# Smaller first and last transfers, a store in quarters, and inner tiles and ranks moved by a slot, in a linear-attention block with three routed linear layers

**Trace summary.** One profiled execution on the slowest core, in us unless ns is written; L12 is line 12 of the kernel. 1 busy time (PEld: TensorE's weight loads), 2 busy tenths in 40 slices (PEclk: granted clock), 3 DMA queues, 4 the chain that ended last, 5 costly groups with the idle time before them and its releaser, 6 DMA issues.

```text
span 1332.0 us, 18691 instructions
## 1 busy us (share of the span) xinstructions
PE 1249.2 (94%) x5412; PEld 812.8 (61%) x5412; DVE 595.3 (45%) x1549; ACT 462.0 (35%) x819; POOL 449.7 (34%) x451
## 2 busy tenths in 40 slices
PE   4999999998999999999999997999889999999992
PEld 2445457887544444444455554544779988888882
DVE  6455333558463663223144443464356671113323
ACT  2333441331322222334244444533345532223322
POOL 3000011111322223433443435432567625444430
PEclk9999999999899999999999999999999999999997
DMA  6212255450895449796699999988899956475535
GB/s 216 99 75 118 94 228 199 158 220 17 303 354 192 177 169 327 272 362 245 248 409 408 419 386 372 331 329 284 306 387 371 356 219 189 148 283 170 177 141 201
DMA packets 95603, 331.67 MB, mean 249 GB/s; under 512 B 13824, under 2 KB 27008, under 8 KB 86048
## 3 DMA queue, kind: packets, MB, share of 16 engines
q0 software_dynamic: 38880, 132.28, 28.7%
q1 hardware_dynamic: 25664, 101.41, 20.5%
q10 hardware_dynamic: 30976, 96.90, 18.3%
HBM read 200.65 MB, written 129.89 MB: 248 GB/s over the span
## 4 chain that ended last, share of the span: by engine, by line
PE 78%; DMA 12%; DVE 4%; POOL 2%; issue 2%; ACT 1%; ACTq 0%; DVEq 0%; POOLq 0%; SPq 0%
PE bank L1308 46%; DMA sorted<-arena 8%; PE bank L1282 6%; PE bank L1128 4%; PE bank L1122 4%; PE bank L1194 3%; PE bank L1326 3%; PE bank L1183 2%; DMA arena<-sorted,pos_up 2%; PE bank L1180 2%; PE bank L1150 2%; PE bank L1319 2%; PE bank L1116 1%; PE bank L1103 1%; PE bank L1211 1%
## 5 line engine op out<-in xcount | busy, mean ns | idle before, releaser
L1308 PE MATMUL bank<-arena 128*128 x2272 | 782.5, 490 | 7.6 <-ACT arena L967 5.5
L1308 PEld LDWEIGHTS bank<-arena 128*128 128x128 f32 x2272 | 417.0, 192 | 234.1 <-issue 208.0
L1852 DVE COPY arena<-bank 128x512 f32<-128x512 f32 x142 | 98.0, 690 | 286.4 <-PE bank L1308 185.5
L723 POOL DMA_INDIRECT arena<-x_d,ids x142 | 138.2, 973 | 219.7 <-PE bank L1282 153.0
L988 ACT ACTIVATE arena<-bank 128x512 f32<-128x512 f32 x142 | 84.7, 597 | 334.2 <-PE bank L1308 238.8
L1282 PEld LDWEIGHTS bank<-ident,arena 128*128 128x128 f32 x852 | 105.1, 145 | 64.5 <-issue 56.5
L1282 PE MATMUL bank<-ident,arena 128*128 128x128 f32 x852 | 130.4, 276 | 7.2 <-DMA arena<-x_d,ids 5.3
L967 ACT ACTIVATE arena<-bank 128x256 f32<-128x256 f32 (+1 forms) x213 | 96.5, 453 | 67.8 <-PE bank L1282 66.7
L1936 DVE COPY arena<-bank 128x512 f32<-128x512 f32 x65 | 44.8, 691 | 149.3 <-PE bank L1282 148.6
L782 POOL DMA_INDIRECT y_d<-arena,slots x71 | 71.8, 1011 | 116.7 <-ACT arena L982 110.3
L717 POOL DMA_INDIRECT arena<-inter_d,ids x71 | 71.5, 1007 | 60.4 <-issue 19.2
(11 more groups left out here) (239 smaller groups left out, 1243.8 us busy)
## 6 DMA issues: line engine op xcount, KB each, us to landing
sorted<-arena ACTq DMA_DIRECT2D x142, 512.0 KB, 5.7
arena<-in_w_gate SPq DMA_DIRECT2D x16, 1024.0 KB, 8.8
arena<-in_w_up SPq DMA_DIRECT2D x16, 1024.0 KB, 8.7
inter_d<-arena ACTq DMA_DIRECT2D x32, 512.0 KB, 7.3
gate_d<-arena SPq DMA_DIRECT2D x8, 1024.0 KB, 3.9
v_d<-arena SPq DMA_DIRECT2D x8, 1024.0 KB, 3.9
arena<-gate_d SPq DMA_DIRECT2D x8, 1024.0 KB, 4.8
arena<-v_d SPq DMA_DIRECT2D x8, 1024.0 KB, 6.8
```

The lines of the kernel that those rows point to most:

```text
L723: pool.indirect_dma_start(rows_in[b], None, x2_d[0:known, :], indexed(ids[r][:, s:s + 1]))\
L1308: ins = pe.matmul(bank[4 + 2 * (g % 2) + h][:, 0:w], rows_t[g % 2][:, k * P:(k + 1) * P], w_sb_all[:, ds(slab * SLAB + (k * width + h * w) ...
L1852: dve.tensor_copy(y_s[g % Y_SLOTS][:, 512:1024], bank[5 + 2 * (g % 2)][:, :])\
```

**Old kernel.**

| what | value |
|---|---|
| time, median of 3 runs | 1331.24 us (1328.79 to 1331.95) |
| the profiled execution's own time | 1333.78 us |
| its span | 1332.0 us |
| TensorE busy | 1249.2 us (94%) |
| VectorE / ScalarE / GpSimd busy | 595.3 / 462.0 / 449.7 us |
| mean busy share of the DMA engines, 470 to 900 us | 0.87 |
| TensorE's waits for others in the list of waits, the largest | 15.6 us once (start), 12.5 us in 3, 5.5 us in 4, 5.3 us in 2, 4.6 us once |

**Reference program.**

```python
x = x + attn(layernorm(x))          # attn norms its input once more
x = x + ffn(layernorm(x))

# attn: normed [4096,256] -> hid = silu(normed @ W_h + b_h) -> v, gate [4096,512] each
#       qk = silu(normed @ W_qk + b_qk), four affine heads of it
#       attn = relu(quad_q @ quad_k.T / 64 + bias) ** 2     within groups of 64
#       out = (attn @ v + lin_q @ (lin_k.T @ v / n)) * gate
#       return out @ W_out + b_out + x

def _moe_linear(x, router_w, expert_w):            # K = 2 of 8 experts
    logits = x @ router_w.T
    vals, idx = jax.lax.top_k(logits, K)
    probs = jax.nn.softmax(vals, axis=-1)
    combine = jnp.einsum('tk,tke->te', probs, one_hot(idx))
    return sum(combine[:, e:e + 1] * (x @ expert_w[e].T) for e in range(8))

g, u = _moe_linear(xt, router_gate, w_gate), _moe_linear(xt, router_up, w_up)   # 256 -> 1024
d = _moe_linear(silu(g) * u, router_down, w_down)                                # 1024 -> 256
```

**Patch.** Eight things differ. (1) The first input transfer is split into four and four tiles, with statistics for four tiles at a time; the other input chunks are sent after the constants have landed. (2) ScalarE waits first only for the two norm constants. (3) In the first macro the bias table and the statistics of the second chunk come later in VectorE's order. (4) The last macro's normed input is made ahead, in a buffer of its own, and VectorE finishes the first gate routing's table before the last two additions. (5) The 4 MB store of the layer's input (`x1_d`) is cut in four, each piece and each early load of an up slab released by a product count. (6) The second eight early gate gathers start at slot 116 instead of 113. (7) The last 16 inner tiles sit in slots 3 to 18 of the third matrix instead of 2 to 17; the ranks of its second routing are computed amid the product of slot 19 instead of behind that of slot 18, and the four table sums are placed behind slots 21 and 22 and amid slots 22 and 23, instead of amid and behind 21 and 22. (8) The output is read and stored in 8 chunks of two tiles for each half instead of 4 of four.

```diff
-CHUNKS = 4
+CHUNKS = 8
+CHUNK = HT // CHUNKS
-EARLY_H.update({113 + 3 * n: HELD_H + n for n in range(HELD_H)})
+EARLY_H.update({116 + 3 * n: HELD_H + n for n in range(HELD_H)})
-INNER_DOWN = {2 + t: HT + t for t in range(HT)}
+INNER_DOWN = {3 + t: HT + t for t in range(HT)}
-WHOLE_DOWN = range(20, 26)
+WHOLE_DOWN = range(21, 26)
...
 # SyncE
-            load_x(0)
+            sp.dma_start(x_sb[:, 0:SUB, :], x_v[:, 0:SUB, :]).then_inc(first_x.sem, 16)
+            sp.dma_start(x_sb[:, SUB:8, :], x_v[:, SUB:8, :]).then_inc(chunk_loaded[0].sem, 16)
             sp.dma_start(buckets, bucket_in).then_inc(buckets_loaded.sem, 16)
+            sp.wait_ge(consts_loaded.sem, 16 * CONSTS)
             for c in range(1, 4):
                 load_x(c)
...
+            words = T * D // HELD
             for e in range(HELD):
+                sp.wait_ge(y_mm.sem, 2 + 8 * e)
                 load_slab(SPARE_SLAB + e, e, w_up)
                 expert_landed(landed)
                 landed += 1
-            sp.dma_start(x1_d[:, :], x_flat).then_inc(x1_stored.sem, 16)
+                sp.wait_ge(y_mm.sem, 6 + 8 * e)
+                sp.dma_start(x1_d[:, e * words:(e + 1) * words], x_flat[:, e * words:(e + 1) * words])\
+                    .then_inc(x1_stored.sem, 16)
...
 # ScalarE
-            act.wait_ge(first_loaded.sem, 16 * FIRST_CONSTS)
-            act.wait_ge(consts_loaded.sem, 16 * CONSTS)
+            act.wait_ge(norm_loaded.sem, 16 * NORM_CONSTS)
...
+            xn_out(M - 1, xn_last, xl_ready)
...
-            x2_root(M - 2)
             turned(0)
+            x2_root(M - 2)
...
 # TensorE, slots of the third matrix
-                if s in (21, 22):
-                    product(g, lambda: add_to_table(DOWN_B, 2 * (s - 21), 7, 0))
+                if s == 19:
+                    product(g, lambda: ranks(DOWN_B, 5, 0))
+                elif s in (22, 23):
+                    product(g, lambda: add_to_table(DOWN_B, 2 * (s - 22) + 1, 7, 0))
                 else:
                     beside(g, s, INNER_DOWN, 5)
-                if s == 18:
-                    ranks(DOWN_B, 5, 0)
-                if s == 20:
+                if s == 21:
                     open_table(DOWN_B, 7, 0)
-                if s == 21:
-                    add_to_table(DOWN_B, 1, 7, 0)
-                if s == 22:
-                    add_to_table(DOWN_B, 3, 7, 0)
+                if s in (21, 22):
+                    add_to_table(DOWN_B, 2 * (s - 21), 7, 0)
...
 # VectorE
+            dve.wait_ge(first_x.sem, 16)
+            chunk_stats(0, SUB)
+            centred(xh, 0, rstd12).then_inc(xh_ready.sem, 1)
             dve.wait_ge(chunk_loaded[0].sem, chunk_loaded[0].landed(0))
-            chunk_stats(0)
-            centred(xh, 0, rstd12).then_inc(xh_ready.sem, 1)
+            chunk_stats(1, SUB)
...
-                if bias is not None:
-                    bias()
-                if next_chunk is not None:
+                if next_chunk is not None and bias is None:
                     chunk_stats(next_chunk)
...
                 dve.tensor_copy(link_n.rearrange("p s q -> p (s q)"), bank[7][:, :]).then_inc(linkn_ready.sem, 1)
+                if bias is not None:
+                    bias()
...
                 dve.tensor_tensor(lin_kv, lin_kv, bank[7][:, :], ALU.add).then_inc(kv_used.sem, 1)
-
-            for c in range(1, 4):
+                if bias is not None:
+                    dve.wait_ge(chunk_loaded[1].sem, chunk_loaded[1].landed(0))
+                    chunk_stats(next_chunk)
+
+            first_pass(0, False, 1, bias_table)
+            for c in range(2, 4):
                 dve.wait_ge(chunk_loaded[c].sem, chunk_loaded[c].landed(0))
-            first_pass(0, False, 1, bias_table)
...
-            projected_half(M - 1, 1, 0)
-            experts(GATE_A)
             one_hots(GATE_A, 2)
             one_hots(GATE_A, 3)
-            projected_half(M - 1, 1, 1)
             close_table(GATE_A, 3, 0)
+            experts(GATE_A)
+            projected_half(M - 1, xn_last, 0, xb_last, xb_last.after(0))
+            projected_half(M - 1, xn_last, 1)
...
-                if s == 18:
+                if s == 19:
                     take_ranks(DOWN_B, 5, 0)
```

More of the change, by code:

```diff
@@ L364, in block_kernel @@
         y_s.append(cut(INNER))
+        xn_last = y_s[2].rearrange("p (s d) -> p s d", s=SUB)
         class OneHots:
@@ L390, in first_rows @@
             return first_of[odd_turn(t) % 2 if late_odd(t) else 0]
-        out_in = [in8[:, c * 2 * INNER:(c + 1) * 2 * INNER].rearrange("p (t k d) -> p t k d", k=2, d=D)
+        out_in = [in8[:, c * INNER:(c + 1) * INNER].rearrange("p (t k d) -> p t k d", k=2, d=D)
                   for c in range(CHUNKS)]
@@ L397, in block_kernel @@
         first_loaded, consts_loaded, later_loaded = sig("first_loaded"), sig("consts_loaded"), sig("later_loaded")
-        consts_made = sig("consts_made")
+        norm_loaded = sig("norm_loaded")
+        consts_made, first_x = sig("consts_made"), sig("first_x")
         buckets_loaded, bucket_oh, emb_chosen = sig("buckets_loaded"), sig("bucket_oh"), sig("emb_chosen")
@@ L416, in block_kernel @@
         xn_ready, xb_ready = sig("xn_ready"), sig("xb_ready")
+        xl_ready, xb_last = sig("xl_ready"), sig("xb_last")
         root4_asked, root4_made, rstd4_made = sig("root4_asked"), sig("root4_made"), sig("rstd4_made")
@@ L449, in block_kernel @@
         out_stored = sig("out_stored")
+        out_loaded = [sig(f"out_loaded{c}") for c in range(CHUNKS)]
         def give(eng, *signals):
@@ L471, in block_kernel @@
         AHEAD_DOWN = 4
-        FIRST_CONSTS, CONSTS, LATER_CONSTS = 4, 6, 5
+        NORM_CONSTS, FIRST_CONSTS, CONSTS, LATER_CONSTS = 2, 2, 6, 5
         block = ctx.enter_context(nc.Block())
@@ L614, in take_products @@
                     sp.dma_start(out_in[c].rearrange("p t k d -> p t (k d)"),
-                                 rows.rearrange("(t p k) d -> p t (k d)", p=P, k=2)).then_inc(chunk_loaded[c].sem, 16)
+                                 rows.rearrange("(t p k) d -> p t (k d)", p=P, k=2)).then_inc(out_loaded[c].sem, 16)
             def put_out(part):
@@ L696, in _, with add_bias @@
             pool.wait_ge(later_loaded.sem, 16 * LATER_CONSTS)
-            with pool.Fori(0, M // 2) as it:
+            def add_bias(xn, added):
+                alone(pool)
+                pool.tensor_tensor(xn, xn, bo_row.unsqueeze(1).to_broadcast([P, SUB, D]), ALU.add)\
+                    .then_inc(added.sem, 1)
+            for b in range(2):
+                pool.wait_ge(xn_ready.sem, xn_ready.after(b))
+                add_bias(xn_s[b], xb_ready)
+            pool.wait_ge(xl_ready.sem, xl_ready.after(0))
+            add_bias(xn_last, xb_last)
+            with pool.Fori(1, M // 2 - 1) as it:
                 for b in range(2):
                     pool.wait_ge(xn_ready.sem, xn_ready.after(it * 2 + b))
-                    alone(pool)
-                    pool.tensor_tensor(xn_s[b], xn_s[b], bo_row.unsqueeze(1).to_broadcast([P, SUB, D]), ALU.add)\
-                        .then_inc(xb_ready.sem, 1)
+                    add_bias(xn_s[b], xb_ready)
+            pool.wait_ge(xn_ready.sem, xn_ready.after(M - 2))
+            add_bias(xn_s[0], xb_ready)
             def indexed(column):
@@ L729, in gather_gate_early @@
                 if n == 0:
-                    pool.wait_ge(x1_stored.sem, 16)
+                    pool.wait_ge(x1_stored.sem, 16 * HELD)
                     pool.wait_ge(x2_ready.sem, x2_ready.after(M - 1))
@@ L865, in load @@
                 act.dma_start(dst, src).then_inc(loaded.sem, 16)
-            load(g_col[:, :], ln_g, first_loaded)
-            load(b_col[:, :], ln_b, first_loaded)
+            load(g_col[:, :], ln_g, norm_loaded)
+            load(b_col[:, :], ln_b, norm_loaded)
             load(wqk_sb, w_qk.rearrange("(k p) n -> p k n", p=P), first_loaded)
@@ L894, in two_macros @@
                     act.wait_ge(link_ready.sem, link_ready.room(m))
+                    act.wait_ge(consts_loaded.sem, 16 * CONSTS)
                     act.activation(qk_t, bank[2][:, :], ACT.Silu, bias=bqk_col[:, :]).then_inc(qkt_ready.sem, 1)
@@ L916, in x_tile, with xn_out @@
                 return x_sb[:, ds(t, 1), :].rearrange("p a d -> p (a d)")
-            def xn_out(m, b):
+            def xn_out(m, xn, ready):
                 for s in range(SUB):
                     t = m * SUB + s
-                    ins = act.activation(xn_s[b][:, s, :], x_tile(t), ACT.Identity, bias=shift[:, ds(t, 1)],
+                    ins = act.activation(xn[:, s, :], x_tile(t), ACT.Identity, bias=shift[:, ds(t, 1)],
                                          scale=gain[:, ds(t, 1)])
-                ins.then_inc(xn_ready.sem, 1)
+                ins.then_inc(ready.sem, 1)
             def x2_root(m):
@@ L949, in _ @@
             act.wait_ge(shift_made.sem, shift_made.after(0))
-            xn_out(0, 0)
-            xn_out(1, 1)
```

(67 more changed lines are left out.)

**Effect.** Run time went down by 1.4%.

| | median | runs |
|---|---|---|
| before | 1331.60 us | 1328.79 to 1333.33, 4 runs |
| after | 1311.83 us | 1310.67 to 1316.08, 4 runs |
| ratio after / before | 0.9859 | 95% interval 0.9831 to 0.9887 |

The change makes the kernel 19.8 us faster, 1.4%. The profiled execution of after took 1312.24 us, with a span of 1310.5 us, 21.5 us less than before's. TensorE is busy for almost the same time, 1246.5 us against 1249.2 us: nearly all that was won is time in which it stood still. (The busy time of a matmul already holds part of a slow clock, so a restart at the lower clock shows in the length of the first rows behind a stop.)

What follows compares the result with a forecast made beforehand. TensorE is busy 1249 of 1332 us, so only its stops and slow restarts can be won. Terms 3 + 4.5 + 1.5 + 4.5 + 5 + 4.5 - 2.7 + 2, some 22 us, less 1, give 1310 us; range 1301 to 1321.

Steps and rivals of the forecast that it cites:

- stops that move: Whole kernel: 1 us dropped from the summed gain for stops that move elsewhere.
- Start: First transposes about 3 us earlier; second statistics behind the value biases remove the 2.56 us stop at 35.81 and restart: 4.5 us.
- statistics of four tiles and half the first transfer bring the transposes 3 us earlier: Kernel start: statistics of four tiles instead of eight and half the first transfer bring first transposes about 3 us earlier.
- First routing: Into the first expert products: two 0.68 us additions and the table of experts no longer precede the row table: 1.5 us.
- Store in quarters: Layer input store: the 2.78 us stop at 407.25 comes while one 4 MB store holds up product stores; with restart 4.5 us.
- Later gate gathers: From slot 116: the worst stop, 8.78 us at 833.80, waits for gathers sharing queues with them; about half goes, 5 us.
- Inner tiles of the third matrix one slot later: Third matrix: removes the stop of 3.10 us at 954.33 and its restart, 4.5 us.
- the late ranks of its second routing: Third matrix: ranks about 3 us later; row gathers of slots 25 and 26, already late at 1107.39, as much later: +2.7 us.
- Output in smaller chunks: End: with chunks half as large, scaling starts about 1.5 us before 1316.68 and the last store is smaller: 2 us.
- The rival of the forecast: Where DMA engines are 87% busy, transfers collide anew, inner tiles wait longer; with late routing eats all: 1336 us; slower 0.02.

**Why the prediction was right, and where it was not.**

The forecast was 1310 us, within 1301 to 1321 us, faster with 0.94; measured were 1311.83 us, so the sum came out within 2 us. It was a sum of eight terms, less 1 us for stops that move. Their total held better than some of the terms did, and that is in part luck: the gate gathers brought 1 us more than forecast, the inner tiles with the late ranks 1 to 2 us less, the start, the store and the output some 1 us less each.

The main cause of the gain is that TensorE stands still for less time in four places, and that the end behind the last product is shorter. Two of the five parts carry most of it. (1) The start: with its parts alone in the kernel before, the kernel took 1323.79 us against 1330.21 us, 6.4 us less. (2) The second eight gate gathers three slots later: that one constant alone made it 1324.26 us, 6.0 us less, and put back in the new kernel it cost 5.9 us. (3) The divided store gives some 3.6 us (put back whole, 1315.41 us against 1311.83 us, with overlapping runs; 3.2 us in the mean of traces). (4) At the first routing the traces show 1 to 3 us. (5) From the last product's copy to the end it is 1.2 us less. The first routing and the output had no run of their own. Together that is 18 to 20 us of the 19.8 us, each part known to some 2 us.

Start, forecast 3 + 4.5 us: the trace has 3.65 us at the first transposes and 7.7 us at the second macro, so the size was right in the trace; the timed difference of the start alone was 6.4 us. But the step "statistics of four tiles and half the first transfer bring the transposes 3 us earlier" does not stand as a term by itself. With VectorE's old order put back beside the early start, TensorE waited 7.20 us for the value biases instead of 2.56 us, the second macro started 0.4 us later than in the kernel before, and the kernel took 1319.7 us. VectorE's chain, not TensorE's, set when the biases came, and that chain ended no earlier: four small instructions in it took 5.89 us beside a large instruction of GpSimd, against 2.18 us in the kernel before, where VectorE had come to them 2.7 us later, after standing 3.60 us for the rest of the input. So in this kernel the early start is worth nothing without the new order. The two terms stand or fall together.

First routing, forecast 1.5 us: 2.4 us in one trace (10.1 us of lead at the first product, 7.7 us of them from the start). The kernel with the old inner slots has the same code there and a lead of 8.6 us, and the one with the start alone in the kernel before has 7.1 us. So it is between 1 and 3 us, and TensorE's stop of 1.56 us for the first row table is gone. That fits the forecast; no run changed this part alone.

Store in quarters, forecast 4.5 us: the cause is right. With the store whole ScalarE stood 7.37 to 9.28 us for a product store and TensorE for ScalarE; in quarters both stops are gone. Whether the division or the release between products does it was not separated. The size was read from one profile. Four profiles with the store whole had stops of 2.78, 2.54, 2.06 and 0.87 us, and only the first two a restart at the lower clock; the timed difference is 3.6 us.

Later gate gathers, forecast 5 us from half of an 8.78 us stop: the first term that missed. The whole stop went, 10.7 us with its restart between the two kernels that differ in this alone. Of that some 2 us were lost by the end of the up products and some 5 us in the first slots of the third matrix, which the forecast did not have. The net of 6 us hides both. The forecast gave shared queues as the reason. They are the smaller part: in the kernel before GpSimd stood for 14.19 us in front of the first of these gathers, by the code for the store of the last gate product, and the gathers of inner tile 13 stood behind it in the same stream; with the gathers put back in the new kernel, those of tile 13 went out 6.4 us later and were used 8.4 us later. Moving the gathers three slots later moves the point at which the third matrix may begin to gather, as its first row gather waits until the last of them is used: with a kernel that was 22.7 us ahead by then, it was only 11.4 us ahead, and TensorE stopped there 2.75 us for rows.

Inner tiles of the third matrix one slot later, forecast 4.5 us, with 2.7 us against it for the late ranks of its second routing: the second term that missed. With the old slots back the kernel took 1311.76 us, the same as the new 1311.83 us. The stops for the inner tiles did go (5.78 and 2.87 us with the old slots), but waits for rows came in their place, 5.9 us in two, as the new kernel's row gathers stand behind the inner tile's gathers. By the traces the later slots win 3.4 us together with the later gate gathers (and 4.8 us, what was forecast, without them), and the late ranks cost 3.1 us instead of 2.7. The step that failed is that a stop that disappears gives its whole length while another part of the change makes the next gathers late: net 0.3 us instead of 1.8 us.

Output in smaller chunks, forecast 2 us: the scaling starts 2.0 us earlier, 1.2 us arrive, since the smaller instructions of VectorE take 1 us more in sum (12.6 against 11.6 us).

The rival of the forecast, new collisions of transfers that eat all (1336 us), is seen in one place only, the 4 to 5 us in the first slots of the third matrix, and there the traces show a later start of GpSimd's gathers rather than a collision.

**What to carry to other kernels.**

Before an engine is fed earlier, follow the chain of the engine that feeds it next: if that chain does not end earlier, the early start turns into a longer wait, and only the two changes together pay. Look also at what an instruction that has moved now runs beside. In a hand-ordered stream a transfer that must wait for a late store holds back everything written behind it; write it where its condition is already met, and look at what hangs on its completion, because that moves as well. A stop seen in one profile near a large transfer has a size of its own in every run; take it from several before it enters a sum.

**What the runs showed of the hardware.**

Four small instructions of VectorE took 5.89 us together instead of 1.38 us when a large GpSimd instruction ran at the same time. Timeline after; the first row is the four of VectorE, the second GpSimd's:

```profile
18.96 5.89 DVE L1449 TENSOR_SCALAR arena<-x_sb,mean,rstd 128x256 f32<-128x256 f32 x4
19.20 4.55 POOL L697 TENSOR_TENSOR arena<-arena 128x2048 f32<-128x2048 f32 x1 [12.90 <-DVE arena L1485]
```

Four of the same line and size took 1.38 us at 14.12 in the kernel before, with GpSimd idle; 1.38 + 4.55 = 5.93 us is, within 0.04 us, what they take beside the other, as if they had stopped for its whole length. One of the four has nearly all of it: the longest took 4.62 us, the shortest 0.40 us. That agrees with the Trainium skill, SBUF — State Buffer, section "SBUF: two separate sides", which says that VectorE and GpSimd share one pair of ports as an exclusive lock, so that while one of them holds it for an instruction the other fully blocks; of VectorE's instructions it counts those in a mode that takes both its pairs of ports, or, against a GpSimd instruction that reads SBUF, those with two inputs in SBUF. It is the reason that the traces show for VectorE's chain at the start ending no earlier when it began earlier. In the kernel before, the same four instructions came at 21.30, met only the last 1.06 us of GpSimd's and took 2.18 us, 0.80 us more than alone. Behind them in the new kernel stand the two instructions for the first group products, which start at 24.77, so VectorE, whose first statistics began 1.98 us earlier (5.49 against 7.47), came to that point 1.06 us later than before (23.71). Nothing waited for it there, as the value biases were the next to be missed.

At the store of the layer's input, eight matmuls of a product took 5.39 us after a stop of 2.78 us and after one of 2.54 us, but 3.69 us after 2.06 us and after 0.87 us; undisturbed they take 3.60 us. The granted clock over the first 5.2 us of those matmuls was 0.67 of full speed (2.4 GHz) behind the two longer stops, so part of them ran at the lower level (1.2 GHz), and 1.00 behind the two shorter ones. So two kernels that differ by 0.5 us in such a stop can differ by 2.2 us behind it, which is part of why single stops make poor terms of a sum. The length of the stop alone does not decide: in the new kernel eight transposes took 1.07 us after a stop of 2.07 us, and the next eight 1.63 us, at a granted clock of 0.62, after one of only 1.69 us right behind it.
